# Two attention phases: order of the turns on four engines, banks of the products, and a column split of the first queries and keys

## The diff under test

In `l0` the output transposes go to `psP`, the banks of the other transposes, and no longer to `psW`; the dense products then alternate between the two banks of `psW`; the steps of a turn stand in another order on PE, ACT, DVE and POOL. In `l3` the first product of the queries and that of the keys are cut into two halves of 256 columns, the first halves ahead of the wait for the last two tiles of the transposed input; a few steps of ACT, DVE and POOL change places.

```diff
-    q_bank, k_bank, v_bank = ((0, 1, 1), (0, 0, 0), (1, 0, 1, 1)) if proj else ((0, 0, 0), (1, 1, 1), (0, 1, 0, 1))
-    oT_bank = (1, 1, 1, 0)
+    q_bank, k_bank, v_bank = ((1, 1, 0), (0, 0, 1), (1, 1, 1, 1)) if proj else ((0, 0, 0), (1, 1, 1), (0, 1, 0, 1))
...
# ACT and DVE, oT_parts; PE, out_transposes
-            nc.scalar.activation(oT_hi[:, t], psW[oT_bank[t]][:, 0:D]...
+            nc.scalar.activation(oT_hi[:, t], psP[:, t % 2, 0:D]...
-                ins = nc.tensor.transpose(psW[oT_bank[t]][:, c * P:(c + 1) * P], o_rows[...], ident[:])
+                ins = nc.tensor.transpose(psP[:, t % 2, c * P:(c + 1) * P], o_rows[...], ident[:])
...
# ACT, plain_turn
             eT_copy(i, 0)
+            exponentials(i, 1)
             values(i, 3)
-            exponentials(i, 1)
             if ahead:
                 hT_parts(i + 1, 2)
                 hT_parts(i + 1, 3)
...
# PE
+        def product(bank, s, c, cols):
+            return split_matmul(nc, bank[:, cols], w_cols(s, slice(c * P, (c + 1) * P)), h_cols(cols))
...
# PE, projected_turn
             wait_apart(s_read, i * TILES + 3)
-            weigh(i, 0)
+            scores(i, 3)
             if ahead:
                 pe.wait_ge(eT_set, i * TILES + 1)
                 transposes(n, 2)
...
                 project(i - 1, 3, 0)
+            wait_apart(s_read, i * TILES + 4)
+            weigh(i, 0)
+            pe.wait_ge(hT_set if ahead else eT_set, n * TILES + TILES if ahead else i * TILES + 1)
+            exp_transposes(i, 1)
+            if ahead:
+                pe.wait_ge(v_set, i * TILES + 4)
+                queries(n, 0)
             wait_apart(o_set, i * TILES + 1)
-            scores(i, 3)
-            pe.wait_ge(v_set, i * TILES + 4)
+            weigh(i, 1)
             out_transposes(i, 0)
             if ahead:
                 if not opening:
                     pe.wait_ge(y_read, i * TILES)
-                pe.wait_ge(hT_set, n * TILES + TILES)
-                queries(n, 0)
-            else:
-                pe.wait_ge(eT_set, i * TILES + 1)
-            exp_transposes(i, 1)
-            if ahead:
-                pe.wait_ge(oT_set, i * TILES + 1)
+                keys(n, 0)
+            pe.wait_ge(oT_set, i * TILES + 1)
+            exp_transposes(i, 2)
+            if ahead:
+                pe.wait_ge(q_set, n * KC + 1)
                 values(n, 0)
-            wait_apart(s_read, i * TILES + 4)
-            weigh(i, 1)
...
+            wait_apart(o_set, i * TILES + 2)
+            weigh(i, 2)
             out_transposes(i, 1)
...
             wait_apart(o_set, i * TILES + 3)
             weigh(i, 3)
+            out_transposes(i, 2)
+            if ahead:
+                pe.wait_ge(y_read, i * TILES + 1)
+                keys(n, 1)
+                pe.wait_ge(q_set, n * KC + 2)
+                values(n, 1)
+            out_transposes(i, 3)
...
                 wait_apart(k_set, n * KC + 3)
                 scores(n, 0)
+                values(n, 2)
...
# PE, plain_turn
+            first_half, second_half = slice(0, 2 * P), slice(2 * P, COLS)
...
                 transposes(n, 3)
+                pe.wait_ge(v_set, i * TILES + 3)
+                product(psW[q_bank[0]], Q, 0, first_half)
             wait_apart(s_read, i * TILES + 4)
             weigh(i, 0)
             if ahead:
-                pe.wait_ge(v_set, i * TILES + 3)
-                pe.wait_ge(hT_set, n * TILES + TILES)
-                queries(n, 0)
-            else:
-                pe.wait_ge(eT_set, i * TILES + 1)
+                pe.wait_ge(v_set, i * TILES + 4)
+                product(psW[k_bank[0]], K, 0, first_half)
+            pe.wait_ge(hT_set if ahead else eT_set, n * TILES + TILES if ahead else i * TILES + 1)
             exp_transposes(i, 1)
             if ahead:
-                pe.wait_ge(v_set, i * TILES + 4)
-                keys(n, 0)
+                product(psW[q_bank[0]], Q, 0, second_half).then_inc(q_done, 1)
+                product(psW[k_bank[0]], K, 0, second_half).then_inc(k_done, 1)
```

More of the change, by code:

```diff
@@ L306, in projected_turn @@
             less_maximum(i, 1)
+            residual(i, 0)
             if not opening:
                 result(i - 1, 3)
-            residual(i, 0)
+            less_maximum(i, 2)
             residual(i, 1)
-            less_maximum(i, 2)
             less_maximum(i, 3)
@@ L315, in projected_turn @@
             residual(i, 2)
+            residual(i, 3)
             result(i, 0)
-            residual(i, 3)
             result(i, 1)
@@ L332, in plain_turn @@
                 roots(i + 2)
+            result(i, 1)
             residual(i, 2)
-            result(i, 1)
             residual(i, 3)
@@ L390, in oT_parts @@
             act.wait_ge(oT_done, i * TILES + t + 1)
-            nc.scalar.activation(oT_hi[:, t], psW[oT_bank[t]][:, 0:D].rearrange("p (c n) -> p c n", c=KC), ACT.Copy)\
+            nc.scalar.activation(oT_hi[:, t], psP[:, t % 2, 0:D].rearrange("p (c n) -> p c n", c=KC), ACT.Copy)\
               .then_inc(oT_hi_set, 1)
@@ L413, in projected_turn @@
                 hT_parts(i + 1, 3)
-            exponentials(i, 1)
             if not opening:
                 y_copy(i - 1, 3, 0)
-            oT_parts(i, 0)
+            eT_copy(i, 1)
             if ahead:
                 queries(i + 1, 0)
-            eT_copy(i, 1)
+            oT_parts(i, 0)
             exponentials(i, 2)
@@ L423, in projected_turn @@
                 keys(i + 1, 0)
+            eT_copy(i, 2)
+            exponentials(i, 3)
             oT_parts(i, 1)
-            eT_copy(i, 2)
             y_copy(i, 0, 0)
+            eT_copy(i, 3)
             if ahead:
                 queries(i + 1, 1)
-            exponentials(i, 3)
             oT_parts(i, 2)
-            eT_copy(i, 3)
-            if ahead:
-                keys(i + 1, 1)
             if further:
@@ L436, in projected_turn @@
             if ahead:
-                queries(i + 1, 2)
+                keys(i + 1, 1)
+            oT_parts(i, 3)
             if further:
@@ L440, in projected_turn @@
             if ahead:
+                queries(i + 1, 2)
                 keys(i + 1, 2)
-            oT_parts(i, 3)
-            y_copy(i, 1, 1)
+            y_copy(i, 1, 0 if ahead else 1)
             if not ahead:
@@ L460, in plain_turn @@
             eT_copy(i, 1)
+            exponentials(i, 2)
             if ahead:
                 keys(i + 1, 0)
-            exponentials(i, 2)
             eT_copy(i, 2)
+            exponentials(i, 3)
             if ahead:
                 keys(i + 1, 1)
-            exponentials(i, 3)
             if further:
@@ L488, in _ @@
             queries(0, 0)
+            keys(0, 0)
             queries(0, 1)
-            keys(0, 0)
-            queries(0, 2)
             keys(0, 1)
             keys(0, 2)
+            queries(0, 2)
         else:
@@ L595, in oT_parts @@
             dve.wait_ge(oT_hi_set, i * TILES + t + 1)
-            nc.vector.tensor_tensor(oT_lo[:, t], psW[oT_bank[t]][:, 0:D].rearrange("p (c n) -> p c n", c=KC),
+            nc.vector.tensor_tensor(oT_lo[:, t], psP[:, t % 2, 0:D].rearrange("p (c n) -> p c n", c=KC),
                                     oT_hi[:, t].bitcast(F32), ALU.subtract).then_inc(oT_set, 1)
@@ L618, in _ @@
         maximum(0, 0)
-        if proj:
-            least(0, 0)
         before = step.n
@@ L625, in projected_turn @@
             step.turn(i, before if ahead else before - 2)
+            if not opening:
+                values(i, 2)
             add_bias(i, 1)
@@ L632, in projected_turn @@
             values(i, 3)
-            least(i, 1)
-            row_output(i, 0)
+            add_bias(i, 3)
             if ahead:
@@ L637, in projected_turn @@
                 hT_parts(i + 1, 3)
-            add_bias(i, 3)
+            least(i, 0)
+            row_output(i, 0)
             maximum(i, 2)
+            maximum(i, 3)
+            least(i, 1)
             oT_parts(i, 0)
-            maximum(i, 3)
-            least(i, 2)
+            row_output(i, 1)
             if further:
@@ L646, in projected_turn @@
                 values(i + 1, 0)
-            row_output(i, 1)
             oT_parts(i, 1)
+            least(i, 2)
+            row_output(i, 2)
             if further:
@@ L651, in projected_turn @@
             least(i, 3)
-            row_output(i, 2)
+            row_output(i, 3)
+            oT_parts(i, 2)
             if ahead:
                 values(i + 1, 1)
-            oT_parts(i, 2)
-            row_output(i, 3)
+            oT_parts(i, 3)
             if ahead:
-                values(i + 1, 2)
                 add_bias(i + 1, 0)
                 maximum(i + 1, 0)
-            oT_parts(i, 3)
-            if ahead:
-                least(i + 1, 0)
         def plain_turn(i, opening, ahead, further):
@@ L723, in transposes @@
             ins.then_inc(hT_done, 1)
+        def product(bank, s, c, cols):
```

(80 more changed lines are left out.)

## The program it belongs to

```python
h = relu(layernorm(x))                      # before every layer
# l0: 12 heads of 32, with an output projection
q, k = h @ Wq.T, h @ Wk.T
v = h @ Wv.T + bv
a = softmax(q k^T * 384 ** -0.5 + adj)      # rows whose scores are all 0 give 0
x = x + (a v) @ Wo.T + bo
...
# l3: 12 heads of 32, no output projection
q, k, v = h @ Wq + bq, h @ Wk + bk, h @ Wv + bv
s = q k^T / sqrt(32) + beta * adj, where adj > 0, else -9e15
x = x + softmax(s) v
```

## Where the time went without the edit

| | value |
|---|---|
| median time | 2984.88 us |
| profiled execution: its own time, its span | 2989.08 us, 2987.0 us |
| granted TensorE clock over the span | 0.967 of full speed |
| busy: PE, DVE, ACT, POOL | 93%, 60%, 42%, 37% |
| `l0`, 130 to 630 us: PE busy per 100 us, granted clock | 90.3 to 91.6 us, 0.97 to 0.98 |
| `l3`, 2480 to 2880 us: PE busy per 100 us, granted clock | 95.4 us, 0.96 to 0.97 |

### Its profile

How to read it: one execution, slowest core, us unless ns; L and a number is a source line. 1 busy time by engine, 2 the same in 40 slices (tenths; PEclk the granted TensorE clock), 3 DMA queues, 4 the chain that set the end, 5 groups by cost and what they waited for, 6 DMA issues and landing times. The chain is left out here.

```text
span 2987.0 us, 75491 instructions
## 1 busy us (share of the span) xinstructions
PE 2778.8 (93%) x29312; PEld 2366.3 (79%) x29312; DVE 1785.4 (60%) x4227; ACT 1260.3 (42%) x2212; POOL 1091.1 (37%) x1081
## 2 busy tenths in 40 slices
PE   6999999996899999999986999999999969999998
PEld 5777777775788888888866888888888857777877
DVE  5656665664454455445445777787878755555554
ACT  3444343443444444444423334343433325555554
POOL 1323332333232233323322344444444334444444
PEclk9999999998999999999997999999999989999999
DMA  4211211212321122112103111111111121222221
GB/s 136 63 45 60 61 59 46 67 51 72 104 65 42 53 74 64 41 53 74 49 21 96 38 53 53 47 57 47 58 47 50 34 81 58 78 72 77 84 70 54
DMA packets 186659, 183.15 MB, mean 61 GB/s; under 512 B 79568, under 2 KB 186064, under 8 KB 186576
## 3 DMA queue, kind: packets, MB, share of 16 engines
q1 hardware_dynamic: 186576, 181.99, 19.8%
HBM read 131.61 MB, written 50.33 MB: 61 GB/s over the span
## 5 line engine op out<-in xcount | busy, mean ns | idle before, releaser
L52 PE MATMUL l_psW<-w_hi,l_hT_hi 128*128 128x384 f32 x1920 | 681.6, 355 | 0.1
L52 PE MATMUL l_psW<-w_hi,l_hT_lo 128*128 128x384 f32 x1920 | 647.4, 337 | 0.0
L52 PE MATMUL l_psW<-w_lo,l_hT_hi 128*128 128x384 f32 x1920 | 645.1, 336 | 0.0
L52 PE MATMUL l_psW<-l_hT_hi,w_hi 128*128 128x512 f32 x1152 | 484.4, 420 | 40.3 <-DVE l_hT_lo L532 19.8
L52 PE MATMUL l_psW<-l_hT_hi,w_lo 128*128 128x512 f32 x1152 | 459.9, 399 | 0.0
L52 PE MATMUL l_psW<-l_hT_lo,w_hi 128*128 128x512 f32 x1152 | 458.3, 398 | 0.0
L52 PEld LDWEIGHTS l_psW<-w_hi,l_hT_hi 128*128 128x128 f32 x1920 | 361.8, 188 | 36.1 <-issue 24.6
L52 PEld LDWEIGHTS l_psW<-w_lo,l_hT_hi 128*128 128x128 f32 x1920 | 362.8, 189 | 0.8
L52 PEld LDWEIGHTS l_psW<-w_hi,l_hT_lo 128*128 128x128 f32 x1920 | 361.6, 188 | 0.0
L52 PEld LDWEIGHTS l_psW<-l_hT_hi,w_hi 128*128 128x128 f32 x1152 | 222.3, 193 | 106.4 <-issue 42.0
L284 POOL TENSOR_TENSOR l_s_d<-l_s_b,l_mx 128x768 f32<-128x768 f32 x128 | 188.7, 1474 | 257.8 <-ACT l_e_x L375 144.6
(11 more groups left out here) (160 smaller groups left out, 5269.5 us busy)
## 6 DMA issues: line engine op xcount, KB each, us to landing
after_l<-l_xr SPq DMA_DIRECT2D x192, 192.0 KB, 1.9
l_xl<-after_l SPq DMA_DIRECT2D x47, 768.0 KB, 4.6
l_xr<-after_l SPq DMA_DIRECT2D x32, 768.0 KB, 4.5
l_xl<-in_x SPq DMA_DIRECT2D x16, 768.0 KB, 5.3
l_xr<-in_x SPq DMA_DIRECT2D x64, 192.0 KB, 2.4
l_xr<-after_l SPq DMA_DIRECT2D x64, 192.0 KB, 2.3
out_x<-l_xr SPq DMA_DIRECT2D x64, 192.0 KB, 1.9
l_adj<-in_adj SPq DMA_DIRECT2D x48, 128.0 KB, 2.3
```

The source lines that it names most:

```text
L52: last = nc.tensor.matmul(out, lhs[a](c), rhs[b](c), start=(m == 0), stop=(m == n - 1))
```

## On the chip

New time over old: 0.9581, so faster.

The changed kernel takes 2861.6 us (median) against 2984.8 us; the ratio is 0.9581, 95% interval 0.9562 to 0.9600. One of the four executions of the changed kernel took 4569 us at a granted clock of 0.63, for a reason that no run shows; the ratio leaves it out, and the other three took 2856.1 to 2861.6 us.

The account below looks back on a forecast made before the run. The prediction took PE to bound the kernel where the change acts. From 2985 us it took 47 us for the first attention phase (40 waits, 7 clock) and 32 us for the last, giving 2906 us, range 2875 to 2945 us.

Parts of the forecast that it names:

- The bound: In both attention phases PE, busy 91% and 95%, bounds; only its waits and lower-clock stretches can be won.
- The first phase, waits: In `l0`, PE's waits before output transposes (32.8 us) and behind copies of values (14.3 us): 40 of 47 us go.
- The first phase, clock: In `l0`, lower clock that the waits cost: about 7 us more to go.
- The last phase: In `l3`, 19 us of waits for the last transposed-input tile and 21 us of lower clock go; split costs 8: net 32.
- The rival: `l3` halves held at 0.19 us by weight loads, new DVE-queue waits in `l0`: about 2995 us; slower by over 0.2%: 0.04.

## Looking back

### Why the forecast was right in direction and too small

The forecast was 79 us, from 2985 to 2906 us; the kernel became 123 us faster, 2861.6 us. The main cause is that PE no longer stands still in the middle turns of the two attention phases, and that its granted clock no longer falls there. By the two profiled executions, which lie 127 us apart, the first attention phase gave 84.7 us, of which gaps between PE's steps are about 65 us (4.65 us in each of 14 middle turns) and the lower clock about 18 us (1.63 us in 11 turns); the last attention phase gave 42.8 us.

- **The bound.** The forecast said that PE bounds the kernel and that only its waits and its stretches at 1.2 GHz can be won. That held: the phases between kept their time within 0.3 us, and the granted clock of a middle turn went from 0.95 or 0.96, in most of them, to 1.00.

- **The first phase, waits: the step that failed.** The forecast took two rows of PE's waits, 32.8 us before the output transposes and 14.3 us behind copies of the values, and expected 40 of these 47 us to go. It left out two further waits of the same turns, 11.1 us of the scores for the output rows and 6.4 us of the exponentials' transposes for the exponentials. It also took the recorded idle for the whole gap: at a stop PE's last matmul is still counted as busy while nothing new is issued, 0.8 us a turn (3.87 us recorded, 4.65 us by the starts). The term measured about 65 us: 50 us for the two waits that it had counted (3.56 us a turn by the starts) and 15 us for the two left out (1.09 us a turn).

- **The first phase, clock: mis-sized.** It was put at 7 us. The forecast had priced the lower clock from one turn of the last phase at 1.4 us a turn and did not carry that price to the first, where the longest wait was longer (1.97 us). Such a wait was followed by a stretch at half clock in 11 of 14 turns, 1.63 us each, 18 us.

- **The last phase: 32 us forecast, 42.8 us measured.** The forecast read a wait of 1.25 us in each of 15 turns, for the last tiles of the transposed input; that was right (1.32 us by the starts). It took the clock to fall behind it in all 15 turns for 21 us; it fell in 10, about 15 us. Cutting the first product of the queries and that of the keys into two halves each was put at 8 us and costs 5 us (0.34 us a turn). Missed was a gap of 0.54 us a turn ahead of the first weighing, 8 us, where PE waited for DVE to read the last scores; the profile shows it as "issue". A half product now fills it. These terms make about 38 us. The other 4 us or so lie outside the middle turns and were not followed up; the same code of this phase took 567.9 us in the kernel before and 563.8 us in a run that left it alone, so that two executions differ by as much.

- **Which part of the change did it.** The forecast gave the last phase's gain to the two half products. With the products whole again the kernel took only 9 us longer (2870.7 us): the wait for the last tiles was then 0.38 us, because ACT came to them 0.86 us earlier by its new order, and no clock fell. The order gave about 1.9 of the 2.6 us a turn, the halves 0.7 us. For the first phase the forecast named PE's order and the alternating banks. DVE's order carries a good part. In the kernel before, moving 2.5 us of statistics on DVE behind the row output that PE needs, with PE's order and all banks as they were, took 38 us off and freed that phase's middle turns of the lower clock. In the changed kernel, putting the statistics and one copy of values ahead of that row output cost 82 us, all the gain of the first phase; the statistics alone cost 7 us. So the new order of PE tolerates 2.5 us of other work on DVE there (with 1.93 us more it lost another 45 us), and does not tolerate a copy that itself waits for the product just ahead. The 82 us are no measure of what DVE's order gave, since they come from a wait that the old order of PE did not have: 3.45 us a turn, against the 1.97 us of before. Alternating banks is a small part where it was tried: three products in a row in one bank cost 8 us.

- **The rival.** The forecast's way to end slower was that halves of 256 columns would be held at 0.19 us by their weight loads. They start 0.12 us apart, although each weight load is recorded with 0.19 us: loads of neighbouring matmuls overlap. Its second half, new waits of DVE's queue in the first phase, did not come either, as the middle turns have no recorded wait of PE; with statistics and copy put ahead of the row output they did come. Its price of 2995 us does not add up: 40 us for the halves less the 19 us of the wait gives 3006 us, and 2985 us with the clock's 21 us won as well.

- **What stays open.** The rest of the first phase's gain, 3.0 us a turn between the old kernel with its statistics moved and the changed one, is found in the traces gap by gap (0.80 us at the output transposes, 0.61 at the scores, 0.61 and 0.35 behind values' copies, 0.48 at the exponentials). How much of it is owed to the new banks of the output transposes and how much to the order wasn't tried apart, nor were the new orders of ACT and POOL in this phase.

### What to carry to other kernels

Where one engine is over 90% busy, take its program turn by turn and measure from start to start, not by the recorded idle alone; list every wait of that turn, since small ones add up. Then look at the queue of the engine that ends each wait: work that nobody needs soon (here statistics two groups ahead), and above all work that itself waits for the busy engine, belongs behind the result that the busy engine needs next. Price a wait of 1.3 to 3.5 us on TensorE with the slower clock behind it, here 1.5 us or more on top in most turns.

### What was not expected of the hardware

- The granted clock fell after short waits. A gap of 1.3 us more than usual between starts was followed by matmuls at 1.2 GHz in 10 of 15 turns of the last phase, one of 2.1 us in 11 of 14 turns of the first, one of 3.5 us in each middle turn when statistics and the values' copy were put ahead of the row output on DVE. Equal waits in the other turns were followed by none: a turn of 44.0 us in the first phase had a granted clock of 0.96 and the next, of 42.4 us, had 1.00.
- Waits of 0.3 to 0.7 us, up to four in a turn, left the clock at 1.00: in the old kernel with its statistics moved (0.68 us the longest), and with 0.38 us once a turn in the changed kernel with its products whole, and with its statistics ahead of the row output. Between 0.7 and 1.3 us nothing was measured.
- The extra time comes in portions. With one wait of 2.2 us a turn (a second pass of statistics on DVE), the turns were 40.0, 41.5 or 43.0 us long.
- Matmuls of 256 columns, each with a fresh weight load, cost hardly more than their columns: 0.12 us apart, where 384 columns are 0.17 to 0.18 us and 512 are 0.23 us.
